# Layer 1 of a graph network entirely as float32r halves, with evenly spread gathers

### What does this kernel compute?

```python
def conv(h, W, b):
    m = jnp.concatenate([h[dst], h[src], edge_attr], axis=1) @ W + b
    return jax.ops.segment_sum(m, dst, num_segments=n_nodes)
h = jax.nn.relu(conv(x, W1, b1))
h = jax.nn.relu(conv(h, W2, b2))
h = conv(h, W3, b3)
return _layernorm(x + h)
```

### What was edited?

In layer 1 all five groups of a fifth are split (but for its first batch), so `halve` makes five groups of halves, and three more places in SBUF hold them. To make room, the buffer of far targets becomes a ring of two and the scratch space of dynamic DMA is set to 8192 bytes. The gathers of layer 0 are issued 18 per batch, two at each of nine points (three in the first and the last of these batches), where they were 19 at ten points. The gathers of the first two batches of layer 1 are issued with a wait for the first batch's fifths, four gathers for each. In `sum_far` the third part is applied with a block of zeros beside it as a full 128-column weight, where it was 64 columns on alternating sides.

```diff
--- before.py
+++ after.py
@@ -61,7 +61,9 @@
     LAST = (LAYERS - 1) * BATCHES
     WIDE = DENSE + 1
     SPREAD_RING = 3
-    SPLIT_OF = [0, 3, 5]
+    SPLIT_OF = [0, 5, 5]
+    KEPT = 3
+    FAR_RING = 2
...
@@ -92,7 +94,10 @@
     SUM_AFTER = [1, 3, 4, 6, 8, 9]
     FIRST_MASK_AT = 5
     NARROW_ENDS = [0, 2, 5, 7]
-    RELEASES = UNITS
+    RELEASES = UNITS - 1
+    LEAD = FJ // 2
+    FIRST_RUN = 4
+    assert FJ % RELEASES == 0 and (FJ + LEAD) % RELEASES == 0
     MASK_AT = [FIRST_MASK_AT, 19, 28, 42, 54]
     FAR_MASK_AT = [9, 30, 51]
     SPLIT_AT = [1, 13, 22, 36, 45, 58]
@@ -121,6 +126,8 @@
             return ctx.enter_context(nc.semaphore(name))
 
         early_at = -(-nc.sbuf_base // 32) * 32
+        ROOM = T * 2 * D * 4
+        before_halves = sb("before_halves", [P, (3 * ROOM - 1504) // 4])
         attr_stage = sb("attr_stage", [P, RING, FJ * ED])
         is_low = sb("is_low", [P, 2, LOWS, P], bf16)
         masks = sb("masks", [P, 2, J, GW], bf16)
@@ -144,6 +151,10 @@
         third_at = -(-(spread_at + SPREAD_RING * T * WIDE * 4) // 32) * 32
         assert third_at + FIFTHS * HALF * 4 <= blocks_at + BLOCK
         halves_third = nc.alloc_sbuf_tensor_at("halves_third", [P, FIFTHS, T, 2, D], fp32r, offset=third_at)
+        fourth_at = third_at + FIFTHS * ROOM
+        assert fourth_at + ROOM <= blocks_at + BLOCK and early_at + 3 * ROOM <= halves_at
+        halves_early = nc.alloc_sbuf_tensor_at("halves_early", [P, 3, T, 2, D], fp32r, offset=early_at)
+        halves_first = nc.alloc_sbuf_tensor_at("halves_first", [P, T, 2, D], fp32r, offset=fourth_at)
 
         def is_split(layer, b):
 
@@ -158,8 +169,14 @@
             q, r = divmod(b, GROUP_OF)
             if layer == LAYERS - 1:
                 return halves_last[0:L, split_index(layer, b), :, :, :]
-            if r == 2:
+            if r == KEPT:
                 return halves_third[0:L, q, :, :, :]
+            if r > KEPT:
+                if q == 0:
+                    return halves_first[0:L, :, :, :]
+                if q == 1:
+                    return halves_second[0:L, :, :, :]
+                return halves_early[0:L, q - 2, :, :, :]
             return halves_kept[0:L, q, r * HALF:(r + 1) * HALF].rearrange("p (t k d) -> p t k d", t=T, k=2)
 
         def whole_tile(layer, t):
@@ -222,14 +239,17 @@
 
         from_one = sb("from_one", [P, KEYS], fp16)
         ident = sb("ident", [P, P])
-        is_key_flat = sb("is_key", [P, KEY_RING * (COLS + 1)], bf16)
-        is_key = is_key_flat[:, :].rearrange("p (k c) -> p k c", k=KEY_RING)
+        is_key_at = -(-nc.sbuf_base // 32) * 32
+        second_at = is_key_at + (4 * T * D + 2 * T * PARTS * D) * 2
+        is_key_flat = sb("is_key", [P, (second_at + ROOM - is_key_at) // 2], bf16)
+        is_key = is_key_flat[:, 0:KEY_RING * (COLS + 1)].rearrange("p (k c) -> p k c", k=KEY_RING)
+        halves_second = nc.alloc_sbuf_tensor_at("halves_second", [P, T, 2, D], fp32r, offset=second_at)
         group_start = sb("group_start", [1, GROUPS], i32)
-        far_rows = sb("far_rows", [P, 2, FJ, PARTS * D], bf16)
+        far_rows = sb("far_rows", [P, 2, FJ, (PARTS + 1) * D], bf16)
         far_mask_words = sb("far_masks", [P, 2 * FJ * FAR // 2], bf16)
         far_masks = far_mask_words[:, :].bitcast(fp8).rearrange("p (k j n) -> p k j n", k=2, j=FJ)
         far_src = sb("far_src", [P, BATCHES, FJ], i32)
-        far_dst = sb("far_dst", [P, BATCHES, FJ], i32)
+        far_dst = sb("far_dst", [P, FAR_RING, FJ], i32)
         w_src = [sb(f"w_src{n}", [2 * D, D]) for n in range(LAYERS)]
         w_own = [sb(f"w_own{n}", [OWN, D]) for n in range(LAYERS)]
         acc_flat = sb("acc_sb", [P, B])
@@ -349,6 +369,7 @@
         attr_summed = sem("attr_summed")
         far_summed = sem("far_summed")
         narrowed = sem("narrowed")
+        zeros_ready = sem("zeros_ready")
         attr_kept = sem("attr_kept")
         attr_stored = [sem(f"attr_stored{k}") for k in range(2)]
         attr_loaded = [sem(f"attr_loaded{k}") for k in range(2)]
@@ -722,7 +743,7 @@
                 n = FIFTHS * (g - BATCHES) + q
                 words = slice(q * FIFTH * DENSE // 2, (q + 1) * FIFTH * DENSE // 2)
                 into = slice(slot_at(n) // 2, slot_at(n) // 2 + words.stop - words.start)
-                if n - SLOTS >= FIFTHS * BATCHES:
+                if n - SLOTS >= FIFTHS:
                     used, fifth = divmod(n - SLOTS, FIFTHS)
                     sp.wait_ge(spread_used, unit_at(BATCHES + used, (fifth + 1) * GROUP_OF - 1) + 1)
                 elif n >= SLOTS:
@@ -779,7 +800,9 @@
                 start = start_of(sp, b * PER_BATCH + NEAR)
                 sp.dma_start(far_src[:, b, :], src[bass.ds(start, FAR_GROUP)].rearrange("(p j) -> p j", j=FJ)
                              ).then_inc(far_src_loaded[b % 2], DMA)
-                sp.dma_start(far_dst[:, b, :], dst[bass.ds(start, FAR_GROUP)].rearrange("(p j) -> p j", j=FJ)
+                if b >= FAR_RING:
+                    sp.wait_ge(far_masked, far_masked_of(b - FAR_RING))
+                sp.dma_start(far_dst[:, b % FAR_RING, :], dst[bass.ds(start, FAR_GROUP)].rearrange("(p j) -> p j", j=FJ)
                              ).then_inc(far_dst_loaded[b % 2], DMA)
 
             sp.wait_ge(group_start_ready, 1)
@@ -870,7 +893,7 @@
 
                         pool.wait_ge(far_summed, g - 1)
                 nc.gpsimd.indirect_dma_start(
-                    far_rows[:, g % 2, j, :], None, parts_d[layer],
+                    far_rows[:, g % 2, j, 0:PARTS * D], None, parts_d[layer],
                     bass.IndirectOffsetOnAxis(ap=far_src[:, g % BATCHES, j:j + 1], axis=0)).then_inc(far_landed[g % 2], DMA)
 
             def gather_batch(g):
@@ -895,13 +918,20 @@
 
             gathered = 0
             for g in range(BATCHES - 1):
+                rows = FJ if 0 < g < BATCHES - 2 else FJ + LEAD
                 for point in range(RELEASES):
                     wait_release(g, point)
-                    for n in range(gathered, min(gathered + (2 if point < RELEASES - 1 else 1), BATCHES * FJ)):
+                    for n in range(gathered, gathered + rows // RELEASES):
                         gather_rows(*divmod(n, FJ))
-                        gathered = n + 1
+                    gathered += rows // RELEASES
             assert gathered == BATCHES * FJ
             for g in range(BATCHES, ALL):
+                if g == BATCHES:
+                    for n in range(2 * FJ):
+                        if n and n % FIRST_RUN == 0 and n // FIRST_RUN <= FIFTHS:
+                            pool.wait_ge(block_used, n // FIRST_RUN)
+                        gather_rows(g + n // FJ, n % FJ)
+                    continue
                 if g % BATCHES == 0:
 
                     gather_batch(g)
@@ -1223,6 +1253,7 @@
             find_bases([LISTS], BATCHES)
             ordered(nc.vector.engine_nop())
             piece_bases(PIECES - 1)
+            nc.vector.memset(far_rows[:, :, :, PARTS * D:(PARTS + 1) * D], 0.0).then_inc(zeros_ready, 1)
 
             def make_low(b, n):
                 m = (b * BUILDS + n) // LOWS
@@ -1292,7 +1323,7 @@
                 shape = [P, js.stop - js.start, FAR]
                 nc.vector.scalar_tensor_tensor(
                     out=far_masks[:, b % 2, js, :],
-                    in0=far_dst[:, b, js].rearrange("p (j a) -> p j a", a=1).to_broadcast(shape),
+                    in0=far_dst[:, b % FAR_RING, js].rearrange("p (j a) -> p j a", a=1).to_broadcast(shape),
                     scalar=float(b * B + DENSE - 1),
                     in1=from_one[:, 0:FAR].rearrange("p (a n) -> p a n", a=1).to_broadcast(shape),
                     op0=ALU.subtract, op1=ALU.is_equal, saturate=False).then_inc(far_masked, 1)
@@ -1486,21 +1517,23 @@
             def halve(q):
 
                 dve.wait_ge(block_used, q + 1)
-                order = [2, 1, 0]
-                three = [[parts[0:L, 1, (q * GROUP_OF + r) * T:(q * GROUP_OF + r + 1) * T, k, :] for k in range(PARTS)]
-                         for r in range(3)]
-                for r in order:
-                    step(nc.vector.tensor_tensor(sums[0:L, r, :, :], three[r][0], three[r][1], ALU.add))
-                for r in order:
-                    dve.wait_ge(dve_step, steps[0] - 2)
-                    step(nc.vector.tensor_tensor(sums[0:L, r, :, :], sums[0:L, r, :, :], three[r][2], ALU.add))
-                dve.wait_ge(dve_step, steps[0])
-                for r in order:
-                    step(nc.vector.tensor_copy(halves_of(1, q * GROUP_OF + r)[:, :, 0, :], sums[0:L, r, :, :]))
-                for r in order:
-                    dve.wait_ge(dve_step, steps[0] - 2)
-                    step(nc.vector.tensor_tensor(halves_of(1, q * GROUP_OF + r)[:, :, 1, :], sums[0:L, r, :, :],
-                                                 halves_of(1, q * GROUP_OF + r)[:, :, 0, :], ALU.subtract))
+                for rows in ([4, 3], [2, 1, 0]):
```

(25 more changed lines are left out.)

### What does the profiler show before the change?

One profiled execution on the slowest core, in us unless ns is written; L12 is line 12 of the kernel. 1 busy time (PEld: TensorE's weight loads), 2 busy tenths in 40 slices (PEclk: granted clock), 3 DMA queues, 4 the chain that ended last, 5 costly groups with the idle time before them and its releaser, 6 DMA issues.

```text
span 2760.0 us, 53486 instructions
## 1 busy us (share of the span) xinstructions
PE 2532.5 (92%) x19203; PEld 1739.6 (63%) x19203; DVE 1917.6 (69%) x4349; ACT 2009.9 (73%) x2852; POOL 1668.9 (60%) x1391
## 2 busy tenths in 40 slices
PE   1499999999999999999999999999997888888887
PEld 0155555555555555555566777777766777777776
DVE  6999999999999999999853333333333555555454
ACT  5699898899899899898614555555555777777776
POOL 5344445454444345345347777777757877777876
PEclk9699999999999999999999999999998999999999
DMA  4443443443543533534558777787775777777774
GB/s 95 110 163 115 157 153 114 174 135 115 183 126 118 187 116 119 188 115 128 202 177 268 256 258 250 261 258 255 255 243 191 242 242 233 241 245 241 235 246 119
DMA packets 257349, 519.43 MB, mean 188 GB/s; under 512 B 153953, under 2 KB 189783, under 8 KB 253888
## 3 DMA queue, kind: packets, MB, share of 16 engines
q1 hardware_dynamic: 152596, 299.50, 33.3%
q10 hardware_dynamic: 57404, 146.14, 14.1%
q0 software_dynamic: 47088, 70.34, 10.8%
HBM read 361.98 MB, written 153.81 MB: 187 GB/s over the span
## 4 chain that ended last, share of the span: by engine, by line
PE 67%; POOL 21%; issue 6%; DVE 3%; ACT 1%; DMA 1%; POOLq 0%; SPq 0%; ACTq 0%; DVEq 0%
POOL far_rows L872 21%; PE ps L1600 20%; PE ps L1571 14%; PE ps L1629 12%; PE ps L1615 9%; PE ps L1648 3%; PE ps L1700 2%; PE ps L1661 2%; PE ps L1701 2%; PE ps L1665 1%; ACT blocks L955 1%; PE ps L1686 1%; PE ps L1675 1%; DVE is_key L1243 0%; DMA far_rows<-in_dst 0%
## 5 line engine op out<-in xcount | busy, mean ns | idle before, releaser
L872 POOL DMA_INDIRECT far_rows<-parts,far_src x1350 | 1615.7, 1197 | 1044.2 <-issue 418.3
L955 ACT ACTIVATE blocks<-ps 128x505 fp8e4<-128x505 f32 x1875 | 1117.0, 756 | 130.1 <-PE ps L1571 127.7
L1020 ACT CAST spread<-blocks 125x1500 fp32r<-125x1500 fp8e4 x517 | 735.0, 1443 | 355.0 <-PE ps L1615 317.8
L1600 PE MATMUL ps<-blocks,parts 125*128 125x375 fp8e4 x3560 | 937.7, 325 | 4.1 <-ACT blocks L955 2.4
L1484 DVE CAST spread<-blocks 125x1500 fp32r<-125x1500 fp8e4 x468 | 451.2, 965 | 676.0 <-PE ps L1615 672.9
L1571 PE MATMUL ps<-is_key,is_low 128*128 128x505 bf16 x1875 | 700.7, 383 | 31.7 <-DMA w_own<-in_L_gnn_W 12.8
L1243 DVE TENSOR_SCALAR is_key<-from_one,parts 128x500 bf16<-128x500 f16 x1875 | 603.2, 353 | 2.1 <-PE ps L1571 1.3
L1615 PE MATMUL ps<-spread,halves_last 125*128 125x376 f32 x2500 | 501.6, 348 | 88.2 <-ACT spread L1020 84.5
L1615 PEld LDWEIGHTS ps<-spread,halves_last 125*128 125x128 f32 x2500 | 424.9, 192 | 139.0 <-ACT spread L1020 128.1
L1600 PEld LDWEIGHTS ps<-blocks,parts 125*128 125x128 bf16 x3560 | 321.0, 99 | 259.3 <-issue 45.9
L1629 PE MATMUL ps<-blocks,parts 125*64 125x375 fp8e4 x3560 | 356.7, 329 | 0.0
(11 more groups left out here) (146 smaller groups left out, 1559.5 us busy)
## 6 DMA issues: line engine op xcount, KB each, us to landing
blocks<-counts SPq DMA_DIRECT2D x250, 937.5 KB
counts<-blocks ACTq DMA_DIRECT2D x25, 4687.5 KB
far_rows<-parts,far_src POOLq DMA_INDIRECT x1350
far_masks<-far_masks_kept SPq DMA_DIRECT2D x50, 281.2 KB, 3.0
attr_stage<-in_edge_attr SPq DMA_DIRECT2D x125, 88.0 KB
far_masks_kept<-far_masks SPq DMA_DIRECT2D x25, 281.2 KB, 12.4
h_rows<-rows ACTq DMA_DIRECT2D x49, 128.0 KB
own_sb<-attr_sums ACTq DMA_DIRECT2D x49, 95.7 KB
```

What stands on the lines that cost most here:

```text
L872: nc.gpsimd.indirect_dma_start(far_rows[:, g % 2, j, :], None, parts_d[layer], bass.IndirectOffsetOnAxis(ap=far_src[:, g % BATCHES, j:j + ...
L955: nc.scalar.activation(blocks[:, b % 2, :, n * W:(n + 1) * W], build[:, c % BUILD, 0:COLS].rearrange("p (t w) -> p t w", w=W), ACT.Copy, s ...
L1020: nc.scalar.copy(spread[0:L, u % SPREAD_RING, :, 0:DENSE], counted(g, t, T)).then_inc(act_spread, 1)
L1600: nc.tensor.matmul(acc_ps(g), parts[0:L, layer % 2, whole_tile(layer, t), 0:2, :].rearrange("p k d -> p (k d)"), moving, start=alone, stop ...
```

### How long did it take before?

| | us |
|---|---|
| time, median of 3 runs (2756.02 to 2758.84) | 2757.76 |
| the profiled execution: its own time | 2761.81 |
| the profiled execution: its span | 2760.0 |

### What did the forecast say?

The prediction took GpSimd's gathers to bound layer 1's batches and TensorE layer 0: +29 us in layer 1, +12 us less perhaps 3 in layer 0, 0 to +3 at layer 1's start, sum +39 us, so 2796 us, range 2760 to 2818.

### Faster or slower?

Run time went up by 1.6%.

The kernel became slower: 2801.47 us (median of 8 runs, 2798.02 to 2807.82) against 2756.59 us (8 runs, 2753.98 to 2758.84), a ratio of 1.0163 with a 95% interval from 1.0152 to 1.0174. That is 44.9 us; the two profiled spans differ by 39.7 us (2799.7 against 2760.0), because the profiled execution of the kernel before took 2761.81 us, 5.2 us above the median.

What follows compares the result with a forecast made beforehand.

Steps and rivals of the forecast that it cites:

- the sum of +39 us: Whole kernel: layer 1 +29 us, layer 0 +12 us less 3, start of layer 1 0 to +3, layer 2 unchanged.
- the largest term: Layer 1's batches: at 26.8 us each, 1.2 us longer, times 24, they add 29 us.
- GpSimd then sets the batch: Layer 1: once TensorE's work shrinks, GpSimd's 18 gathers per batch, which never stop, set the batch's length.
- The prediction's own comparison, layer 2: Layer 2, where VectorE spreads 12 groups per batch, as evidence for layer 1: a gather takes 1.20 us there.
- 26.8 us a batch, times 24: Layer 1: each batch gets 1.2 us longer under GpSimd's gathers, +29 us over 24 batches.
- gathers get longer: Layer 1: gathers will not stay at 1.11 us as VectorE spreads 12 groups instead of 7; layer 2 shows 1.20 us.
- TensorE loses about 3 us: Layer 1: splitting 40 whole tiles cuts TensorE's batch from 25.6 to 22.6 us, or 23.1 with wider far matmuls.
- The start of layer 1, 0 to +3 us: Start of layer 1: halving delays VectorE's first spreads some 13 us, but two batches' gathers take longer; 0 to +3 us.
- Layer 0, +12 us, of which 3 may come back: Layer 0, TensorE-bound: far matmuls go from 0.62 to 1.13 us, 25 times 0.5 us; smoother gathers may return 3.
- The strongest other side: Rival: gather length follows TensorE's pace; layer 1 falls to about 23.1 us a batch, time near 2712 us; faster 0.13.
- the gathers follow TensorE's pace: The rival's premise in layer 1: gather length is no property of GpSimd; batches fall to about 23.1 us, 60 us less.

### Why the time came out as forecast, and the reason for it did not

The time was forecast at 2796 us and came to 2801.47 us, slower as forecast. Of the terms of the sum one was right, one was too small and one, the largest, had a wrong cause and came out somewhat too large. That the sum of +39 us meets the +39.7 us between the profiled spans is luck: the largest term was forecast at 29 us and came to about 22 us (24 batches of 0.92 us more), the start of layer 1 was forecast at 0 to 3 us and came to 11.7 us, and the two errors cancel.

**The main cause of the loss.** In layer 1 TensorE's work became shorter (with half of the gathers left out and ScalarE casting one tile of four, a batch took 23.2 us, against 25.57 us before the change), but to feed it ScalarE and VectorE have to spread 25 groups of counts per batch where they spread 15. TensorE uses up two groups in 1.5 us and ScalarE makes one of the two in 1.45 us, so ScalarE has next to no time for its other work. The loop of the two takes 26.4 to 26.5 us a batch, 0.9 us more than the TensorE-bound batch before, and layer 1 lost 20.7 us from the far sum of its third batch to its end. With half of the gathers left out, shortening ScalarE's spreads took the kernel from 2802.3 us to 2727.3 us: the loop is what held it up. That a ring of three groups is too short for ScalarE's other work is argued from the chain of waits and was not tested. With that, 33.5 us of halving before VectorE's first spread (11.7 us more at the start) and the wider far matmuls (9 us in layer 0, and some 6 us of the 20.7 us in layer 1) make up the loss. With the splits alone put back to three groups of five the kernel took 2774.8 us, 26.7 us less; with the low far matmuls alone put back to 64 columns it took 2786.6 us, 14.9 us less. The two make 41.6 us of the 44.9 us.

**"GpSimd then sets the batch": wrong.** The prediction saw that GpSimd never stopped in layer 1 and took it as the limit. With half of the gathers left out the time was 2802.3 us and the batch 26.4 us, unchanged, and in the kernel after TensorE has no wait for gathered rows from 1500 to 1980 us. The step that failed: to read an engine without idle time as the one that sets the step, without asking whether the spread loop, whose two prices (1443 ns and 965 ns) stood on the page, came out at the same height. The prediction's own comparison, layer 2, had the warning in it: there too TensorE waited for ScalarE's spreads (the line of the weight loads with 128.1 us on the page before).

**"26.8 us a batch, times 24": near in size, by luck.** The batch came to 26.5 us because the spread loop happens to lie at nearly the height of the gathers. The gathers do form a second limit: with ScalarE's spreads shortened and all gathers made, TensorE waited for rows in every batch, the time was 2817.9 us and 18 gathers took 27.1 us. That gathers get longer was right too: from 1.11 to 1.14 us in the stretch of 1680 to 1800 us (94.74 us for 83), 1.20 forecast. In the 60 us from 1700 on, the 31 gathers of the kernel after that overlap a VectorE spread last 1.24 us on average, the 10 others 0.95 us; before, 24 last 1.24 us and 19 last 0.96 us. From 1500 to 1980 us after, the 58 gathers that meet no VectorE instruction at all last 0.94 to 0.96 us each. The Trainium skill says in "SBUF — State Buffer", section "SBUF: two separate sides", that a DMA issued by GpSimd can't have its descriptors written while VectorE runs an operation in a two-port mode, which holds the port pair that the two share. The trace is in line with it, with 0.29 us more for a gather that meets such a cast; that the port pair is the reason no run here isolates.

**"TensorE loses about 3 us": right, and worth nothing.** Forecast were 22.6 us a batch, or 23.1 with the wider far matmuls; with both other limits relieved it took 23.2 us, of which about 1.3 us were still waits for spreads. The price of a split tile, 0.19 us, equals that of its weight load: 190 ns for 125 x 128 in float32r, 99 ns for bf16. The Trainium skill, "TensorE: Matmul & The Clock Gate", section "LDWEIGHTS (loading the stationary operand)", gives columns over 1.2 in ns, an estimate of 107 ns for 128 columns; the bf16 load agrees, the float32r load takes 1.8 times that, and the measurement decides.

**"The start of layer 1, 0 to +3 us": too small.** It was +11.7 us. The prediction had VectorE's delay right (13 us; 33.5 us of halving against 19.6) and took the gathers of two batches as the longer way. In the kernel before they were, where the chain runs through GpSimd's gathers from 1411.86 to 1460.59 us. After the change they were not: with part of the halving moved to ScalarE the way to the third far sum became 9 us shorter and the kernel took 2794.1 us, and there TensorE waited for gathered rows again.

**"Layer 0, +12 us, of which 3 may come back": right.** It was +9.0 us, 0.41 us for each far sum. But the sum gave the wider far matmuls no price in layer 1, since GpSimd was to set the batch there, and they cost some 6 us in it.

**The strongest other side**, a batch of 23.1 us and 2712 us, needed both limits gone; with both relieved the kernel took 2727.3 us. That the gathers follow TensorE's pace did not hold: with ScalarE's spreads shortened they lasted 1.20 us, and with half of them left out too, at 23.2 us a batch, 1.29 us (61.98 us for 48, 1680 to 1800 us), where they took 1.14 us with full spreads.

Open: how much of ScalarE's own work (node rows, copies, issue of DMAs) a deeper ring would cover was not tried, and the new order of layer 0's gathers, the smaller ring of far targets and the smaller scratch space were never put back alone. With the splits and the low far matmuls put back, one at a time, 41.6 of 44.9 us are accounted for; if the two add up, not much is left for them.

### What carries over to other kernels?

When work moves off the engine that sets the pace, price the engines that feed it by the same unit (here: two groups of tiles, 1.5 us of TensorE against 1.45 us of ScalarE), with all else that they do, and mind the buffer between them (its depth was not varied here). An engine without idle time need not be the one that sets the step, and where two limits lie within a few per cent, removing one shows nothing: relieve each alone and both together. One-time preparation counts nearly in full if the first work behind it stands in the same engine's order: 13.9 us more of halving cost 11.7 us here. And work added to an engine that waits is not free if it stands in the loop: the wider far matmuls cost some 6 us in layer 1, where TensorE waited in every batch.

### What did the runs show of the hardware?

A gather by GpSimd (128 rows of 384 bytes) takes at least 0.94 us and 0.30 us of issue; it takes 1.24 us on average where it overlaps a VectorE cast of fp8 to float32r. A float32r weight load of 128 columns takes 190 ns on average, and a stream of one such load and one matmul of 376 columns for each tile goes at 189 ns a tile (16 in 3.02 us). Eighteen matmuls of 125 columns with 64-column weights on alternating sides take 0.62 us, with full 128-column weights 1.03 us, though both handle the same 18 sets of rows.
